# Row maxima turned on VectorE instead of TensorE, with a one-matmul causal mask and four row DMAs a group

### Which function is being tuned?

```python
q = _apply_rope(q, cos_sin)
k = _apply_rope(k, cos_sin)
scores = jnp.einsum('bhqd,bhkd->bhqk', q, k) / np.sqrt(HEAD_DIM).astype(np.float32)
causal = jnp.tril(jnp.ones((Tlen, Tlen), dtype=bool))
scores = jnp.where(causal[None, None], scores, -jnp.inf)
attn = jax.nn.softmax(scores, axis=-1)
o = jnp.einsum('bhqk,bhkd->bhqd', attn, v)
```

### What was edited?

The maxima are no longer transposed by TensorE. VectorE transposes nsplit itself, in four instructions of 32 partitions by 32 elements, side by side into the 32 rows of nmax_t. With that the bank of "max" goes out of the turn of the three single banks, and "max" moves in STEP to the place after "B1". The causal mask takes one matmul for each half of the partitions instead of two, with one pair of bf16 operands of powers of two. Each group's rows are loaded by four DMAs instead of eight: each ka DMA takes all four parts of k_rows, each qa DMA reads the two parts of q_rows twice by a broadcast. For this k_rows is stored with a fourth part, so the second store of each batch grows from 256 KB to 512 KB.

```diff
-STEP = ("B1", "p0", "av0", "p2", "B0", "av1", "p4", "max", "A1", "turn", "C", "p6", "project", "unit",
+STEP = ("B1", "max", "p0", "av0", "p2", "B0", "av1", "p4", "A1", "turn", "C", "p6", "project", "unit",
         "av3", "av2", "p8", "A0")
...
-    k_rows = nc.dram_tensor("k_rows", (B, 3, 128, T), f32, kind="Internal").ap()
+    k_rows = nc.dram_tensor("k_rows", (B, 4, 128, T), f32, kind="Internal").ap()
...
                 for a in range(2):
-                    for w in range(2):
-                        to = slice(64 * a + 16 * w, 64 * a + 16 * w + 16)
-                        sp.dma_start(ka[to, cc, :].bitcast(f32), rows(k_rows, w)).then_inc(qk_ld[cc], 16)
-                        sp.dma_start(qa[to, cc, :].bitcast(f32), rows(q_rows, 0)).then_inc(qk_ld[cc], 16)
+                    to, at = slice(64 * a, 64 * a + 32), (G * cc + 2 * a) * T
+
+                    def rows(parts):
+                        return parts[bb].rearrange("r (d h) t -> (r d) (h t)", d=HD)[:, at:at + 2 * T]
+                    sp.dma_start(ka[to, cc, :].bitcast(f32), rows(k_rows)).then_inc(qk_ld[cc], 16)
+                    sp.dma_start(qa[to, cc, :].bitcast(f32),
+                                 rows(q_rows).unsqueeze(0).to_broadcast((2, 2 * HD, 2 * T))).then_inc(qk_ld[cc], 16)
...
-                sp.dma_start(k_rows[n, 2], split[:, 1, s, 0].bitcast(f32)).then_inc(parked[1][s], 16)
+                sp.dma_start(k_rows[n, 2:4].rearrange("a p t -> p a t"),
+                             split[:, 1, s, ::-1].bitcast(f32)).then_inc(parked[1][s], 16)
...
-            def causal(bank, a, to):
+            def causal(a, to):
                 rows = slice(64 * a, 64 * a + 64)
-                for k in range(2):
-                    mask = future[rows, k, :]
-                    if len(to.shape) == 3:
-                        mask = mask.unsqueeze(1).to_broadcast((64, 2, 128))
-                    mm = pe.matmul(to, halves[rows, k, :], mask, start=False, stop=(k == 1), skip_group_check=True)
-                return mm
+                keys = of_key[rows, :]
+                if len(to.shape) == 3:
+                    keys = keys.unsqueeze(1).to_broadcast((64, 2, 128))
+                return pe.matmul(to, of_query[rows, :], keys, start=False, stop=True, skip_group_check=True)
...
-            def maxima(n):
-                bank = take("max", n)
-                pe.wait_ge(S["ns_ready"], n + 1)
-                pe.transpose(bank[0:32, 0:128], nsplit[:, n % 2, :], ident[:, :]).then_inc(S["max_ps"], 1)
...
             def maxima(n):
-                dve.wait_ge(S["max_ps"], n + 1)
+                dve.wait_ge(S["ns_ready"], n + 1)
                 if n >= 2:
                     dve.wait_ge(max_ld[(n - 2) % NG], MAXIMA * ((n - 2) // NG + 1))
-                dve.tensor_copy(nmax_t[:, n % 2, :], bank_of("max", n)[0:32, 0:128]).then_inc(S["max_kept"], 1)
+                for g in range(4):
+                    last = dve.transpose(nmax_t[:, n % 2, 32 * g:32 * g + 32], nsplit[32 * g:32 * g + 32, n % 2, :])
+                last.then_inc(S["max_kept"], 1)
```

More of the change, by code:

```diff
@@ L16 @@
 EPS = 1e-5
-NEG = -1.0e30
 SCALE = float(HD) ** -0.5
@@ L49, in single_uses @@
                 uses += [("p2", s, int(what[1:])), ("p2", s, int(what[1:]) + 1)]
-            elif what == "max" and s + 1 < NN:
-                uses += [("max", s + 1)]
             elif what == "unit" and unit_of(s) is not None:
@@ L55, in single_uses @@
                 uses += [(what, batch_of(s))]
-    return [("max", 0)] + uses
+    return uses
 def attention_block(nc, x, x_t, w_q, w_k, w_v, w_out, w_ffn, mu_r, mu_k, rope_cos, rope_sin, eye,
@@ L80, in attention_block @@
         ident = sb("ident", [128, 128])
-        halves = sb("halves", [128, 2, 128], bf16)
-        future = sb("future", [128, 2, 128], bf16)
+        of_query = sb("of_query", [128, 128], bf16)
+        of_key = sb("of_key", [128, 128], bf16)
         cos = sb("cos", [128, T])
@@ L116, in attention_block @@
         nsplit = sb("nsplit", [128, 2, 32])
-        nmax_t = sb("nmax_t", [32, 2, 128], f32r)
+        nmax_t = sb("nmax_t", [32, 2, 128])
         o_raw = sb("o_raw", [128, T])
@@ L137, in attention_block @@
         ps_v = [single[0], single[1]]
-        ps_x1t, ps_fv = single[0:2], [single[2], ps_av]
         ps_k, ps_r = [pair[s][:, 0:512] for s in range(2)], [pair[s][:, 512:1024] for s in range(2)]
@@ L143, in attention_block @@
             "q_mul qs_mul k_mul ks_mul q_ps qs_ps k_ps ks_ps v_ps v_ready "
-            "pair_full pair_free ns_merged ns_hi ns_ready max_ps max_kept unit_ps unit_kept sum_ps z_ready "
+            "pair_full pair_free ns_merged ns_hi ns_ready max_kept unit_ps unit_kept sum_ps z_ready "
             "p2_ready exp_done v_slot mask_done av_done o_ready den_ready "
@@ L163, in attention_block @@
         use_at = list(turn_of)
+        last_sum = turn_of["project", B - 1] % 3
+        ps_x1t = [single[(last_sum + 1) % 3], single[(last_sum + 2) % 3]]
+        ps_fv = [single[last_sum], ps_av]
         def turns(eng, turn, lead):
@@ L196, in bank_of @@
             return single[turn_of[use] % 3]
-        LOADS = 8 * 16
+        LOADS = 4 * 16
         PARKED = (16, 32)
@@ L217, in load @@
                 for a in range(2):
-                    def rows(parts, first):
-                        return parts[bb, first:first + 2].rearrange("r (d h) t -> (r d) (h t)", d=HD)[
-                            :, (G * cc + 2 * a) * T:(G * cc + 2 * a + 2) * T]
-                    for w in range(2):
-                        to = slice(64 * a + 16 * w, 64 * a + 16 * w + 16)
-                        sp.dma_start(ka[to, cc, :].bitcast(f32), rows(k_rows, w)).then_inc(qk_ld[cc], 16)
-                        sp.dma_start(qa[to, cc, :].bitcast(f32), rows(q_rows, 0)).then_inc(qk_ld[cc], 16)
+                    to, at = slice(64 * a, 64 * a + 32), (G * cc + 2 * a) * T
[4 more added lines that the diff above has]
+                                 rows(q_rows).unsqueeze(0).to_broadcast((2, 2 * HD, 2 * T))).then_inc(qk_ld[cc], 16)
             def late(s):
@@ L267, in _ @@
                         sp.dma_start(qa[64 * a + KS:64 * a + KM, cc, :].bitcast(f32).rearrange("k (x q) -> k x q", q=128),
-                                     nmax_t[16 * a:16 * a + 16, maxed % 2, :].bitcast(f32)).then_inc(max_ld[cc], 16)
+                                     nmax_t[16 * a:16 * a + 16, maxed % 2, :]).then_inc(max_ld[cc], 16)
                 if s >= 0 and far < NN:
@@ L311, in _ @@
             pe.wait_ge(S["v_ready"], B)
-            pe.wait_ge(S["masks"], 2)
+            pe.wait_ge(S["masks"], 8)
             pe.wait_ge(S["consts_in"], 16)
@@ L322, in take @@
                     else:
-                        name = {"max": "max_kept", "unit": "unit_kept", "turn": "ot_ready", "project": "z_ready"}[what]
+                        name = {"unit": "unit_kept", "turn": "ot_ready", "project": "z_ready"}[what]
                         pe.wait_ge(S[name], n + 1)
                 return single[i % 3]
-            def causal(bank, a, to):
+            def causal(a, to):
                 rows = slice(64 * a, 64 * a + 64)
-                for k in range(2):
-                    mask = future[rows, k, :]
-                    if len(to.shape) == 3:
-                        mask = mask.unsqueeze(1).to_broadcast((64, 2, 128))
-                    mm = pe.matmul(to, halves[rows, k, :], mask, start=False, stop=(k == 1), skip_group_check=True)
-                return mm
+                keys = of_key[rows, :]
+                if len(to.shape) == 3:
+                    keys = keys.unsqueeze(1).to_broadcast((64, 2, 128))
+                return pe.matmul(to, of_query[rows, :], keys, start=False, stop=True, skip_group_check=True)
             def first_pass(n, use):
@@ L354, in first_pass @@
                     for a in range(2):
-                        mm = causal(banks, a, banks[:, 512 * a + 384:512 * a + 512])
+                        mm = causal(a, banks[:, 512 * a + 384:512 * a + 512])
                 elif use[0] == "B":
@@ L361, in first_pass @@
                     for a in range(2):
-                        mm = causal(banks, a, banks[:, 512 * a:512 * a + 512].rearrange(
+                        mm = causal(a, banks[:, 512 * a:512 * a + 512].rearrange(
                             "p (k q) -> p k q", q=128)[:, 0:4:3])
@@ L459, in _ @@
                             first_pass(s + 2, what)
-                    elif what == "max":
-                        if 0 <= s + 1 < NN:
-                            maxima(s + 1)
                     elif what == "unit":
@@ L474, in _ @@
                             av(s - 1, int(what[2]))
-                    elif 0 <= s < NN:
+                    elif what[0] == "p" and 0 <= s < NN:
                         second_pass(s, int(what[1]))
@@ L842, in _ @@
             pool.memset(qa[:, :, :].bitcast(f32), 0.0).then_inc(S["rows_set"], 1)
-            pool.memset(halves[:, :, :], 0.0).then_inc(S["fills"], 1)
```

(16 more changed lines are left out.)

### Where does the old version spend its time?

How to read it: one execution, slowest core, us unless ns; L and a number is a source line. 1 busy time by engine, 2 the same in 40 slices (tenths; PEclk the granted TensorE clock), 3 DMA queues, 4 the chain that set the end, 5 groups by cost and what they waited for, 6 DMA issues and landing times.

```text
span 391.4 us, 8969 instructions
## 1 busy us (share of the span) xinstructions
PE 339.7 (87%) x3184; PEld 196.0 (50%) x3184; DVE 309.1 (79%) x486; ACT 235.5 (60%) x432; POOL 164.9 (42%) x284
## 2 busy tenths in 40 slices
PE   5977969999999999999999999999999884977710
PEld 2533535555556555555556555655555433644600
DVE  2886898688888988888989888898888325499974
ACT  2332313476767777677777676777767763655533
POOL 8554621334433443343433443334333330466633
PEclk9998985699999999999999999999999996599975
DMA  4599990223433232322432333233240100000007
GB/s 147 180 277 334 322 313 26 60 61 89 107 76 84 62 83 70 94 63 64 103 83 60 85 91 77 58 86 78 69 103 5 31 0 2 1 0 0 3 0 215
DMA packets 25850, 35.83 MB, mean 92 GB/s; under 512 B 5328, under 2 KB 15312, under 8 KB 25808
## 3 DMA queue, kind: packets, MB, share of 16 engines
q1 hardware_dynamic: 25808, 35.28, 31.9%
HBM read 22.15 MB, written 12.58 MB: 89 GB/s over the span
## 4 chain that ended last, share of the span: by engine, by line
PE 68%; DVE 11%; issue 6%; SPq 4%; DMA 3%; ACT 3%; POOL 2%; DVEq 1%; POOLq 0%; ACTq 0%
PE ps_av L425 20%; PE single L387 16%; PE pair L348 12%; PE pair L334 7%; PE single L451 2%; DVE nmax L652 2%; PE single L434 2%; PE pair L298 2%; PE single L376 2%; DMA sin<-in_rope_sin 2%; PE single L441 1%; DMA xt<-in_x_t 1%; PE single L496 1%; DVE x L737 1%; DVE rot_b L648 1%
## 5 line engine op out<-in xcount | busy, mean ns | idle before, releaser
L553 ACT ACTIVATE probs<-single 128x512 f32<-128x512 f32 x320 | 173.5, 597 | 76.6 <-PE single L387 74.9
L652 DVE TENSOR_REDUCE nmax<-pair 128x8 f32<-128x1024 f32 (+2 forms) x160 | 190.5, 1221 | 30.3 <-PE pair L334 29.9
L892 POOL TENSOR_SCALAR_AFFINE_SELECT probs<-probs 128x512 f32<-128x512 f32 x128 | 80.0, 637 | 151.3 <-ACT probs L553 151.2
L387 PE MATMUL single<-qa,ka 64*128 64x384 f32 (+3 forms) x512 | 87.7, 374 | 2.2 <-ACT probs L553 1.4
L425 PE MATMUL ps_av<-probs,vs 128*32 128x512 f32 (+3 forms) x1024 | 89.5, 445 | 0.1
L387 PEld LDWEIGHTS single<-qa,ka 64*128 64x128 f32 x512 | 48.4, 190 | 64.3 <-ACT probs L553 55.6
L348 PE MATMUL pair<-ka,qa 62*128 62x512 f32 (+3 forms) x512 | 74.5, 356 | 5.0 <-DVE nmax L652 2.6
L334 PE MATMUL pair<-future,halves 64*128 64x256 bf16 (+1 forms) x640 | 59.9, 263 | 0.0
L348 PEld LDWEIGHTS pair<-ka,qa 62*128 62x128 f32 x512 | 46.4, 195 | 15.1 <-issue 6.0
L298 PE MATMUL pair<-xt,wqk_t 128*128 128x512 f32 x64 | 32.5, 655 | 9.9 <-DMA xt<-in_x_t 9.9
L425 PEld LDWEIGHTS ps_av<-probs,vs 128*32 128x32 f32 x1024 | 22.3, 108 | 20.3 <-issue 15.2
(11 more groups left out here) (73 smaller groups left out, 309.4 us busy)
## 6 DMA issues: line engine op xcount, KB each, us to landing
ka<-k_rows SPq DMA_DIRECT2D x128, 64.0 KB, 2.6
qa<-q_rows SPq DMA_DIRECT2D x128, 64.0 KB, 2.7
q_rows<-split SPq DMA_DIRECT2D x8, 512.0 KB, 4.1
k_rows<-split SPq DMA_DIRECT2D x8, 512.0 KB, 4.2
xt<-in_x_t SPq DMA_DIRECT2D x8, 256.0 KB, 4.9
k_rows<-split SPq DMA_DIRECT2D x8, 256.0 KB, 4.7
z_all<-in_x SPq DMA_DIRECT2D x8, 256.0 KB, 3.0
out<-z_all SPq DMA_DIRECT2D x4, 512.0 KB, 4.3
```

Of the source, the lines that this page charges most:

```text
L387: return pe.matmul(bank_of("p2", n, t)[:, at:at + T - 128 * j], ka[rows, cc, tok + 128 * j:tok + 128 * j + 128], qa[rows, cc, tok + 128 * ...
L553: act.activation(probs[:, n % 2, t, :], bank_of("p2", n, t)[:, :], ACT.Exp, scale=SCALE).then_inc(S["exp_done"], 1)
L652: return dve.tensor_reduce(dst, src, AX.X, ALU.max, negate=True)
L892: pool.affine_select(out=view, in_=view, compare_op=ALU.is_ge, fill=0.0, base=0, pattern=[[0, view.shape[1]], [1, 128]], channel_multiplie ...
```

### How long did it take before?

| what | before |
|---|---|
| median of 3 runs | 393.4 us (392.5 to 393.57) |
| profiled execution, its own time | 393.15 us |
| its span in the trace | 391.4 us |
| TensorE busy | 339.7 us, 87% |
| VectorE busy | 309.1 us, 79% |
| ScalarE busy | 235.5 us, 60% |
| GpSimd busy | 164.9 us, 42% |
| share of the chain that ended last | PE 68%, DVE 11%, issue 6%, SPq 4%, DMA 3%, ACT 3% |
| DMA | 35.83 MB in 25850 packets, mean 92 GB/s |

### What did the forecast say?

The prediction took TensorE to set the pace of the 32 steps, with VectorE close behind. It summed 393.4 - 15 (shorter steps) + 1.5 (larger stores) to about 380 us, between 374 and 388.

### Did it help?

Slower: a run takes 6.6% more time than it did.

The changed kernel took 425.3 us (median of 4 runs, 417.95 to 432.42) against 393.49 us (392.5 to 395.85). The ratio is 1.0658, with a 95% interval of 1.0547 to 1.0769: slower.

The account below looks back on a forecast made before the run.

Parts of the forecast that it names:

- the four DMAs saved in each step lie off the path: In the 32 steps, loading each group's rows by fewer DMAs was given no gain in time.
- for the first stage it charged 1.5 us: First stage: eight stores grow by 256 KB each, 9.6 us if fully exposed; most hides, so 1.5 us was added.
- The steps were forecast to gain 15 us: In the steps: from 8.1 to 7.6 us a step over about 30 steps, 15 us less.
- the step it forecast, 7.6 us: Step after the change: TensorE 7.4 us, VectorE 7.35 us, neither without gaps, so 7.6 us was taken.
- A step was taken as 8.1 us: Step before the change: 21 turned maxima from 115 to 285 us, so about 170/21 = 8.1 us.
- TensorE was credited 0.70 us a step for mask and transpose: TensorE's path in a step: half the mask pieces, 0.49 us, and the transpose, 0.21 us, go, leaving 7.4 us.
- VectorE's four transposes were estimated at 0.6 us: VectorE in a step: loses a copy of 0.28 us, gains four transposes of 0.6 us, from 7.0 to 7.35 us.
- the two then stand level and hand the pairs to and fro: In the steps: TensorE and VectorE become level, exchanging two PSUM pairs, so neither runs without gaps; 7.6 us a step.
- The strongest way to a slower kernel: VectorE transposes cost 0.35 us each, steps stay 8.1 us, larger stores delay the start 3 us: 396.5 us; slower, chance 0.06.

### Why was the prediction wrong?

The forecast was 380 us from 393.4, and the kernel took 425.3 us.

**The main cause.** The change loads the q rows of each half by one DMA over 32 partitions that reads 16 rows twice by a broadcast. Its outermost dimension is the two copies, and so the transfer runs on two of the 16 DMA engines: while a group's q loads were pending with hardly anything beside them, the DMA share was 0.12 (1.9 engines) at 46 GB/s, where the loads before showed 0.58 at 139 GB/s. The last load of a group landed 7.2 to 7.5 us after its issue, where the median was 2.7, and other transfers were late as well. With the q rows put back to two DMAs of 16 partitions, and all else of the change kept, the kernel took 382.93 us, a ratio of 0.9743 to the kernel before instead of 1.0658. The broadcast alone in the kernel before took 434.54 us (1.0937). With the q rows by two DMAs and a k load with an outer dimension of 2, but without any broadcast, it took 420.03 us (1.0769). So it is the outer dimension, not the repeated rows, the larger stores or VectorE's transposes.

**The step that failed.** The prediction said of the loads that "the four DMAs saved in each step lie off the path", and gave a DMA a price by its bytes and its number only; for the first stage it charged 1.5 us, and that stage grew by 12.5 us (1.0 us with the q loads split). That the loads lie off the path was true of the old loads: the eight of a group were issued from 184.72 to 188.3 us, the last landed about 2.7 us later, at 191 us, and TensorE came to them at 192.88 us. It was not asked how the new load divides over the engines. The Trainium skill has the rule in "DMA: Bandwidth & Descriptors", "Why a DMA increments its semaphore by 16 and not by 1": the number of engines is the largest up to 16 that divides the slowest dimension (other than 1) of both sides, and for a DMA issued by SyncE they are the lowest-numbered ones. For the first half the trace agrees (2 copies, 1.9 engines). No run here shows the numbers of the engines, but that the eight x loads of 256 KB for the residual took 7.5 us instead of 3.0 fits transfers that share them.

**How a load off the path reached the end.** In the first stage the slow loads of three groups stood before stores and x loads in one queue: the median store of q rows went from 4.1 to 8.7 us, TensorE waited 17.0 us for x instead of 9.9, and VectorE's first row reduction came 12.5 us later. In the steps a group's first load is issued about 8 us before it is needed (184.72 to 192.88 us in the kernel before); the last, issued later and landing after 7.5 us, came just too late, and TensorE waited up to 1.3 us at a time, 14.4 us in 19 waits. The maxima, only 8 KB a write, were issued in the same queue behind these loads; the writes of the maxima made up 16.7% of the chain from 115 to 285 us. Their DMA goes to two partitions at a time, an outer dimension of 2 in both kernels, which would put it on the very engines that the q loads filled. That last link is inferred.

**What was right, and what was mis-sized.** The steps were forecast to gain 15 us; with the q loads split they gained 11.1 us (252.1 to 241.0). The stores were charged 1.5 us; with the k loads they measured about 1 us, not clear of the scatter. Without the slow load the forecast would have held: 382.93 us against 380, in the range of 374 to 388. In part that would have been luck, since the step it forecast, 7.6 us against 7.67, started from one that was too long and a saving that was too large. Three terms were mis-sized:

- A step was taken as 8.1 us, since 170 us held 21 copies of the maxima; the spacing of the projection, which comes every fourth step, gives 7.98 us before the change and 7.67 us after it with the q loads split, 0.31 us less and not the 0.5 us that was used.
- TensorE was credited 0.70 us a step for mask and transpose. The shorter mask alone gave 0.17 us a step. Its pieces of the chain fell from 0.94 to 0.52 us a step, nearly as forecast, but 0.22 us came back in the pieces of the second pass, for a reason that no run shows.
- VectorE's four transposes were estimated at 0.6 us; they take 198 ns each and 0.83 us together, in place of a copy of 0.278 us. VectorE, at 87% before, stands at 95% (161.97 of 170 us) with the q loads split, and TensorE at 97% (164.29). The forecast that the two then stand level and hand the pairs to and fro came true: TensorE waited 4.5 us for pairs in those 170 us and VectorE 6.1 us for TensorE, and the chain of that run goes through both. From 186 to 198 us:

```profile
188.60 1.22 DVE nmax L646
189.81 0.10 DVE nmax_t L675
...
189.93 0.20 DVE nmax_t L675
...
190.56 1.12 DVE nmax L646
191.68 0.04 issue
191.72 0.50 PE pair L350 x3
```

The strongest way to a slower kernel was said to be that the transposes cost 0.35 us each and make VectorE the limit, with 396.5 us. They took 0.2 us each. Turning the maxima on VectorE and nothing else left the time about the same (389.43 us, ratio 0.9954, 0.9915 to 0.9993).

### What carries over to other kernels?

Two loads merged into one DMA are not cheaper for being one: look first at the slowest dimension of both sides. Here 16 and 32 were good and 2 was not. Split a repeat of rows into separate DMAs of 16 or more partitions, or copy the rows in DRAM so that they lie in one piece. After any change of a transfer's shape, compare the DMA share over a stretch in which it is pending throughout and little else is: 0.12 is two engines of sixteen. A transfer off the path has a slack (here about 8 us from issue to use), and the forecast has to compare its landing with that slack, together with all that queues behind it.

### What did the runs show that was not expected?

- The issue took longer as well: the broadcast load held SyncE's queue for 0.61 us (median 615 ns), the k load from two blocks 0.62 us, and the plain loads of 16 or 32 partitions 0.42 us. The writes of the maxima take 0.61 to 0.63 us before the change and after it. But it is no sure mark of a slow transfer: the store of k rows in reversed order, with 128 partitions outermost, took 0.66 us (median), the plain store of k rows 0.36.
- Transfers of a good shape were late beside the slow ones: the 256 KB x loads for the residual took 7.5 us against 3.0, the 192 KB weight load of the channel mix 7.5 against 2.7.
- VectorE's transpose of 32 x 32 float32 took 198 ns, about as much as its reduction of 128 x 12 (168 to 176 ns), and the four in a row took 0.83 us.
- Of the mask's time on the chain 0.42 us a step went away, and about half of that (0.22 us) came back as longer pieces of the second pass, although TensorE was shown busy 169.57 of 170 us with the long mask and 169.55 with the short one: with TensorE busy all the time, taking work from it did not shorten the step by that work.
